# Cross attention of a transformer layer: keys projected transposed and rotated in blocks of four heads, scores on four 32-row tiles, weighing and sums on four 32-column tiles

**Profiler page.** One profiled execution on the slowest core, in us unless ns is written; L12 is line 12 of the kernel. 1 busy time (PEld: TensorE's weight loads), 2 busy tenths in 40 slices (PEclk: granted clock), 3 DMA queues, 4 the chain that ended last, 5 costly groups with the idle time before them and its releaser, 6 DMA issues.

```text
span 258.2 us, 5006 instructions; the slowest of 8 cores (252.1 to 258.2 us)
## 1 busy us (share of the span) xinstructions
PE 230.9 (89%) x1752; PEld 167.9 (65%) x1752; DVE 187.1 (72%) x393; ACT 128.1 (50%) x278; POOL 88.5 (34%) x94
## 2 busy tenths in 40 slices
PE   7728796989999899999989998999999998989980
PEld 6426583868777577787866565666666666867760
DVE  2368373668787888437669799999999868656654
ACT  1246554777788955533565343354453333013671
POOL 6145353310511302110364325186533236000550
PEclk9998799799999999999999999999999999999996
DMA  5999858896877640400000000437993000000001
GB/s 142 273 297 181 197 151 237 153 303 182 217 239 244 188 122 0 162 3 0 3 1 0 3 1 3 156 50 89 158 206 78 0 1 3 0 0 3 0 0 42
DMA packets 16184, 26.39 MB, mean 102 GB/s; under 512 B 1600, under 2 KB 12608, under 8 KB 15904
## 3 DMA queue, kind: packets, MB, share of 16 engines
q1 hardware_dynamic: 13376, 20.04, 28.3%
q0 software_dynamic: 2064, 4.98, 10.3%
q10 hardware_dynamic: 720, 1.05, 1.4%
HBM read 20.83 MB, written 6.55 MB: 106 GB/s over the span
## 4 chain that ended last, share of the span: by engine, by line
PE 68%; DMA 13%; DVE 7%; issue 5%; ACT 4%; POOL 2%; SPq 1%; DVEq 0%; ACTq 0%; POOLq 0%
PE ps L644 14%; PE ps L867 10%; PE ps L847 10%; PE ps L710 5%; DMA scratch_r<-r_sb 4%; PE ps L876 3%; DMA ctx_in<-in_ctx 3%; PE ps L895 3%; PE ps L673 3%; DMA qst<-scratch_q 3%; PE ps L810 3%; PE ps L724 3%; DMA scratch_q<-q_hl 2%; PE ps L954 2%; PE ps L970 2%
## 5 line engine op out<-in xcount | busy, mean ns | idle before, releaser
L1187 ACT ACTIVATE probs<-ps 128x512 f32<-128x512 f32 x64 | 35.7, 600 | 44.1 <-PE ps L847 44.1
L510 POOL TENSOR_TENSOR key<-rot_a,rot_b 128x512 f32<-128x512 f32 x16 | 21.0, 1310 | 82.4 <-DVE rot_b L1302 73.2
L1443 DVE TENSOR_SCALAR probs<-probs 128x512 f32<-128x512 f32 x64 | 42.1, 674 | 8.1 <-ACT probs L1187 7.9
L867 PE MATMUL ps<-probs,val 128*64 128x256 f32 x256 | 34.4, 391 | 0.0
L847 PE MATMUL ps<-q,k_h 64*128 64x256 f32 x256 | 31.3, 303 | 0.8 <-ACT probs L1187 0.8
L847 PEld LDWEIGHTS ps<-q,k_h 64*128 64x128 f32 x256 | 22.0, 185 | 11.8 <-issue 11.4
L644 PE MATMUL ps<-w_hi,c_hi 128*128 128x512 f32 x64 | 29.0, 453 | 0.2 <-DVE w_lo L1270 0.2
L560 POOL TENSOR_TENSOR acc_p<-acc_p,probs 128x512 f32<-128x512 f32 x15 | 19.3, 1289 | 25.9 <-DVE probs L1443 25.9
L1330 DVE CUSTOM_DVE_ANT_0 sc<-ps,bias 128x512 f32<-128x512 f32 x32 | 21.6, 682 | 6.9 <-PE ps L698 6.9
L644 PE MATMUL ps<-w_hi,c_lo 128*128 128x512 f32 x64 | 26.0, 406 | 0.0
L644 PE MATMUL ps<-w_lo,c_hi 128*128 128x512 f32 x64 | 25.7, 401 | 0.0
(11 more groups left out here) (178 smaller groups left out, 469.0 us busy)
## 6 DMA issues: line engine op xcount, KB each, us to landing
scratch_r<-r_sb SPq DMA_DIRECT2D x12, 384.0 KB, 3.0
bias<-scratch_r SPq DMA_DIRECT2D x8, 384.0 KB, 4.0
bias<-scratch_r SPq DMA_DIRECT2D x8, 256.0 KB, 4.1
kst<-k_hl SPq DMA_DIRECT2D x12, 128.0 KB, 5.0
moe_up<-in_upT POOLq DMA_DIRECT2D x4, 352.0 KB, 5.8
ctx_in<-in_ctx SPq DMA_DIRECT2D x4, 256.0 KB, 9.6
stage<-in_xWkv SPq DMA_DIRECT2D x2, 512.0 KB, 10.4
scratch_r<-r_sb SPq DMA_DIRECT2D x4, 256.0 KB, 3.5
```

Source lines behind the costliest of these rows:

```text
L510: pool.tensor_tensor(key[:, i % 2], rot_a[:].rearrange("p h a d -> p h (a d)"), rot_b[:].rearrange("p h a d -> p h (a d)"), ALU.add).then_ ...
L867: mm = pe.matmul(ps[a * XD:(a + 1) * XD, XO_BANKS[p % 2], 0:NQ], val[:, 2 * j + kk, h * XD:(h + 1) * XD], probs_2[:, (2 * d + a) % PROBS, ...
L1187: act.activation(probs_2[:, b % PROBS], ps[:, b % S_RING, :], ACT.Exp, scale=XD ** -0.5).then_inc(exp2_done, 1)
L1443: dve.tensor_scalar(probs_2[:, b % PROBS], probs_2[:, b % PROBS], CLIP_HI, CLIP_LO, ALU.min, ALU.max).then_inc(clip_done, 1)
```

**Timings so far.**

- median of 3 runs: 262.71 us (261.35 to 273.35)
- profiled execution: 260.26 us; span of its slowest core 258.2 us
- busy over the span: PE 230.9 us (89%), DVE 187.1 (72%), ACT 128.1 (50%), POOL 88.5 (34%)
- 100 to 140 us, of 40 us: PE 39.2 busy, DVE 25.1, ACT 19.9, POOL 11.1
- 140 to 200 us (inside the loop of units), of 60 us: PE 59.0 busy, DVE 57.1, ACT 26.5, POOL 28.5
- exponentials of the loop (L1187): 64 of 128x512, 600 ns each
- first and last weighing product (L867): start at 139.6 and 219.3 us
- granted clock of TensorE, 60 to 215 us: 1.00

**Computes.**

```python
# one layer: self attention, cross attention, mixture of experts, each followed by a layer norm
x = _layernorm(x + attn(x))            # 16 heads of 16, relative positions
x = _layernorm(x + xattn(x, ctx_1024)) # the part that changes
x = _layernorm(x + ffn(x))

def _L0_xattn_ref(latents, context, cos, sin, ...):     # heads H = 16 of D = 64
    lat = layer_norm(latents, ln_lat_g, ln_lat_b)
    ctx = layer_norm(context, ln_ctx_g, ln_ctx_b)       # 1024 tokens x 256
    q = (lat @ Wq).reshape(b, n, HEADS, DHEAD).transpose(0, 2, 1, 3)
    k, v = jnp.split(ctx @ Wkv, 2, axis=-1)             # each to b, heads, 1024, 64
    k = apply_rope(k, cos, sin)                         # [k1 cos - k2 sin, k2 cos + k1 sin], k1, k2 of 32
    attn = jnp.einsum('bhnd,bhsd->bhns', q, k) * DHEAD ** (-0.5)
    attn = jax.nn.softmax(jnp.clip(attn, -11.0, 11.0), axis=-1)
    out = jnp.einsum('bhns,bhsd->bhnd', attn, v)
    return out.transpose(0, 2, 1, 3).reshape(b, n, INNER) @ Wo + bo
```

**Patch.** Keys are now projected with the weights as the stationary operand, so that a piece arrives transposed: 128 rows are the same half (32 of 64 dimensions) of four heads, and a piece is four heads by 256 tokens (two such blocks, twelve products of 256 columns). The rotation is two products of 128x512 on VectorE and a subtraction and an addition of 128x256 each on GpSimd; the transposes go. ScalarE copies the high part from SBUF, and GpSimd takes the low part. The loop has 16 units (four heads by 256 keys): 48 score products of 32 rows into four PSUM banks, two exponentials and two clips of 128x1024, 32 weighing products of 32 columns one unit later, and the sums of four heads at once. The values 12 to 15 are projected inside the loop.

```diff
...
+XR = XD // 2
+XG = P // XR
+XQ = XH // XG
+QH = XQ // 2
 PIECES = 2 * CT
+QUARTER = CS // 4
...
 CLIP_HI, CLIP_LO = float(np.exp(CLIP)), float(np.exp(-CLIP))
 JS = CT // 2
-ND = XP * JS
-HPAIRS = XP // 2
-S_RING, PROBS = 3, 8
+ND = XQ * JS
...
     PREP_Q, PREP_K, PREP_V, C_BANKS = (0, 4), (1, 2), (3, 1), (7, 0, 3, 4)
...
+    XS_BANKS, XO_BANKS, Y_BANK, QS_BANK = slice(0, 4), (4, 7), 5, 6
...
+    STEPS = plan(keys={2: (0, 1), 3: (4, 5), 4: (8, 9), 5: (12, 13), 6: (16, 17), 7: (19, 20), 8: (27, 28), 9: (31, 32)},
+                 values={4: (2, 3), 5: (6, 7), 6: (10, 11), 7: (14, 15), 8: (25, 26), 9: (29, 30), 10: (33, 34), 11: (35, 36)})
+
+    SPLIT_STEPS = {0: 0, 1: 1, 4: 2, 8: 3, 12: 4, 16: 5, 20: 6, 23: 7, 31: 8, 35: 9}
+
+    UNITS = {0: 12, 1: 13, 2: 14, 3: 15}
+    Q_UNIT, SUM_UNIT, LAG = 2, 0, 1
...
-    LAG = 2
...
         def keys(i):
 
...
             if i >= 2:
-                pool.wait_ge(kt_mm, i - 1)
-            pool.tensor_tensor(key[:, i % 2], rot_a[:].rearrange("p h a d -> p h (a d)"),
-                               rot_b[:].rearrange("p h a d -> p h (a d)"), ALU.add).then_inc(key_done, 1)
+                pool.wait_ge(khi_done, i - 1)
+                pool.wait_ge(klo_done, i - 1)
+            pool.tensor_tensor(key[:, i % 2, 0], rot_a[:, 0], rot_b[:, 1], ALU.subtract)
+            pool.tensor_tensor(key[:, i % 2, 1], rot_a[:, 1], rot_b[:, 0], ALU.add).then_inc(key_done, 1)
+
+        def low_key(i):
+
+            _, _, _, k_hi, k_lo = kk(i)
...
+                pool.wait_ge(r_mm, N)
+            pool.wait_ge(khi_done, i + 1)
+            pool.tensor_tensor(k_lo, key[:, i % 2], k_hi.bitcast(F32), ALU.subtract).then_inc(klo_done, 1)
...
-                    pool.tensor_tensor(acc_p[:, p % 2], probs_2[:, (b - 2) % PROBS], probs_2[:, b % PROBS], ALU.add).then_inc(accp_done, 1)
+                    pool.wait_ge(den2_mm, p)
                 else:
-                    pool.wait_ge(accp_done, p * ADDS + j - 1)
-                    pool.tensor_tensor(acc_p[:, p % 2], acc_p[:, p % 2], probs_2[:, b % PROBS], ALU.add).then_inc(accp_done, 1)
...
+        def keys(i, chunks=range(KC)):
+
+            half, g, quarter, _, _ = kk(i)
...
+            pe.wait_ge(clo_done, CT // 2 if half else quarter + 1)
+            if i >= 2:
+                pe.wait_ge(rot_done, i - 1)
+            tokens = slice(2 * quarter, 2 * quarter + 2)
+            for c in chunks:
+                for part in range(2):
+                    cols = slice((2 * g + part) * P, (2 * g + part + 1) * P)
+                    for n, (w, a) in enumerate(((w_hi, c_hi), (w_hi, c_lo), (w_lo, c_hi))):
+                        mm = pe.matmul(ps[:, K_BANKS[i % 2], part * QUARTER:(part + 1) * QUARTER], w[:, 0, c, cols], a[:, tokens, c, :],
+                                       start=(c == n == part == 0), stop=(c == KC - 1 and n == 2 and part == 1))
+            if c == KC - 1:
+                mm.then_inc(kk_mm, 1)
+
...
-        def turn_keys(i):
-
-            pe.wait_ge(key_done, i + 1)
...
-            for c in range(HPAIRS):
-                mm = pe.transpose(ps[:, turned_bank(i), c * P:(c + 1) * P], key[:, i % 2, 2 * c:2 * c + 2].rearrange("p a d -> p (a d)"), ident[:])
-            mm.then_inc(kt_mm, 1)
...
-                pe.wait_ge(q2lo_done, p)
-            else:
+            if p == 0:
                 pe.wait_ge(latt_done, KC)
                 pe.wait_ge(wq2_in, 16)
-            for c in range(KC):
-                mm = pe.matmul(ps[:, QD_BANK, 0:NQ], w_q[:, c, p * P:(p + 1) * P], lat_t[:, c, :], start=(c == 0), stop=(c == KC - 1))
+            if p == 1:
+                pe.wait_ge(rot_done, PIECES)
+            if p >= 2:
+                pe.wait_ge(rec_done, 2 * (p - 1))
+            for part in range(2):
+                for c in range(KC):
+                    o = (2 * p + part) * P
+                    mm = pe.matmul(ps[:, queries_bank(p), part * NQ:(part + 1) * NQ], w_q[:, c, o:o + P], lat_t[:, c, :],
+                                   start=(c == 0), stop=(c == KC - 1))
...
         def scores_cross(d):
             p, j = divmod(d, JS)
-            half, pair = divmod(p, HPAIRS)
+            half, g = divmod(p, QH)
             k_hi, k_lo = ((k_h0, k_l0), (k_h1, k_l1))[half]
             if j == 0:
                 pe.wait_ge(q2lo_done, p + 1)
-            pe.wait_ge(klo_done, half * CT + 2 * j + 2)
-            if 2 * d + 1 >= S_RING:
-                pe.wait_ge(exp2_done, 2 * d + 2 - S_RING)
-            for i in SPARE:
-                if SPARE[i] in (2 * d, 2 * d + 1):
-                    pe.wait_ge(vv_done, i + 1)
-            for kk in range(2):
-                keys_at = slice((2 * j + kk) * P, (2 * j + kk + 1) * P)
+            pe.wait_ge(klo_done, p * JS + j + 1)
+            if d:
+                pe.wait_ge(exp2_done, 2 * d)
+            for kk_ in range(2):
+                t = 2 * j + kk_
                 for n, (k_part, part_q) in enumerate(((k_hi, 0), (k_lo, 0), (k_hi, 1))):
-                    for a in range(2):
-                        mine = slice(a * XD, (a + 1) * XD)
-                        mm = pe.matmul(ps[:, (2 * d + a) % S_RING, kk * NQ:(kk + 1) * NQ], k_part[mine, pair, keys_at], q2[mine, p % 2, part_q, :],
-                                       start=(n == 0), stop=(n == 2))
+                    for part in range(2):
+                        for h in range(XG):
+                            mine = slice(h * XR, (h + 1) * XR)
+                            mm = pe.matmul(ps[:, h, kk_ * NQ:(kk_ + 1) * NQ], k_part[mine, 2 * g + part, t * P:(t + 1) * P],
+                                           q2[mine, p % 2, part_q, part, :], start=(n == part == 0), stop=(n == 2 and part == 1))
             mm.then_inc(s2_mm, 1)
...
-                pe.wait_ge(klo_done, min(LATE))
-            for kk in range(2):
-                for a in range(2):
-                    h = 2 * pair + a
-                    mm = pe.matmul(ps[a * XD:(a + 1) * XD, XO_BANKS[p % 2], 0:NQ], val[:, 2 * j + kk, h * XD:(h + 1) * XD],
-                                   probs_2[:, (2 * d + a) % PROBS, kk * NQ:(kk + 1) * NQ], start=(j == kk == 0), stop=(j == JS - 1 and kk == 1))
+                pe.wait_ge(rot_done, PIECES)
+            for kk_ in range(2):
+                for part in range(2):
+                    for h in range(XG):
+                        o = (XG * g + h) * XD + part * XR
+                        mm = pe.matmul(ps[h * XR:(h + 1) * XR, XO_BANKS[p % 2], part * NQ:(part + 1) * NQ], val[:, 2 * j + kk_, o:o + XR],
+                                       probs_2[:, (2 * d + h // 2) % PROBS, h % 2, kk_ * NQ:(kk_ + 1) * NQ],
+                                       start=(j == kk_ == part == 0), stop=(j == JS - 1 and kk_ == part == 1))
             mm.then_inc(pv2_mm, 1)
 
         def sums(p, sources, first=True, last=True):
-            bank, at = sums_place(p)
-
-            for kk in range(2):
-                for a in range(2):
-                    mm = pe.matmul(ps[a * XD:(a + 1) * XD, bank, at:at + NQ], ones[:], sources[a][:, kk * NQ:(kk + 1) * NQ],
-                                   start=(first and kk == 0), stop=(last and kk == 1))
+
+            for kk_ in range(2):
+                for h in range(XG):
+                    mm = pe.matmul(ps[h * XR:(h + 1) * XR, QS_BANK, 0:NQ], ones[:], sources[h // 2][:, h % 2, kk_ * NQ:(kk_ + 1) * NQ],
+                                   start=(first and kk_ == 0), stop=(last and kk_ == 1))
...
                     mm.then_inc(y2_mm, 1)
-
...
                 scores_cross(d)
             if d == ND:
-                pe.wait_ge(q2lo_done, XP)
-                pe.wait_ge(accp_done, XP * ADDS - 1)
-                pe.wait_ge(accd_done, XP * ADDS - 1)
-                sums(XP - 1, (acc_p[:, (XP - 1) % 2], acc_d[:, (XP - 1) % 2]), last=False)
+                pe.wait_ge(rec_done, 2 * (XQ - 1))
+                pe.wait_ge(accp_done, 2 * (XQ * ADDS - 1))
+                pe.wait_ge(accd_done, XQ * ADDS - 1)
+                sums(XQ - 1, (acc_p, acc_d), last=False)
             if d >= LAG:
                 weigh(d - LAG)
-            pieces(UNITS.get(d, ()))
...
+                pe.wait_ge(q2lo_done, p + 1)
...
+                sums(p - 1, (acc_p, acc_d))
+            if j == Q_UNIT and p + 1 < XQ:
                 queries(p + 1)
-            if j == 1 and 0 < p < XP:
-                pe.wait_ge(accp_done, p * ADDS)
-                pe.wait_ge(accd_done, p * ADDS)
-                sums(p - 1, (acc_p[:, (p - 1) % 2], acc_d[:, (p - 1) % 2]))
             if d in PROJECTS:
                 project(PROJECTS[d])
 
...
@@ -1057,29 +1049,30 @@
...
-            act.wait_ge(kt_mm, i + 1)
-            act.copy(k_hi[:, :, t * P:(t + 1) * P], ps[:, turned_bank(i), :].rearrange("p (h k) -> p h k", k=P)).then_inc(khi_done, 1)
+                act.wait_ge(v_mm, 2)
+            if i == CT:
+                act.wait_ge(s_mm, N)
+            act.wait_ge(key_done, i + 1)
```

(68 more changed lines are left out.)

286 lines of the change are left out of this document (122 added, 164 removed).

**Outcome.**

| | before | after |
|---|---|---|
| median of 4 runs, us | 262.03 | 275.77 |
| profiled execution, span of its slowest core | 258.2 | 268.1 |
| TensorE busy, its mean granted clock on that core | 230.9, 0.972 | 222.9, 0.941 |
| VectorE, ScalarE, GpSimd busy | 187.1, 128.1, 88.5 | 169.3, 124.2, 113.1 |
| VectorE busy in 140 to 200 us, of 60 us | 57.1 | 43.8 |

A forecast was written before the change was run, and what follows sets the result against it. The prediction took VectorE to bound the loop, TensorE close behind, and TensorE to bound ahead of it. About -5 us in the loop, -4 ahead and +1 in the drain gave 254 us, range 243 to 267.

The forecast's parts named there:

- 5 in the loop of units: Loop of 16 units: estimated at 75 us against 80 before, about -5 us, as serial order keeps most of VectorE's saving back.
- What bounds the loop: Loop, 140 to 200 us: VectorE, busy 57.1 of 60 us, taken as the bound, with TensorE (59.0) close behind.
- The 80 us of the forecast: Loop of units: the length taken for the kernel before, against which 75 us was estimated after the change.
- Four row tiles at once: Score products in the loop: four 32-row tiles expected to run at once, a little less well than the 64-row pairs.
- The strongest way to the other side: Loop scores: 32-row products not running four at a time, 1.3 us more per unit or 21 us, 270 us total; no separate chance.
- One set of score banks: Loop: unit d+1 waits for both exponentials of unit d; a cycle is at least 3.8 us, 61 us for 16.
- 75 us in all: Loop: estimated total of the 61 us of cycles with queries, sums, projections and four value pieces in between.
- GpSimd has room for the low keys: Low keys, 0.675 us each, about four in the loop, leave VectorE; GpSimd was said to have room for them.
- Ahead of the loop 4 us less: Ahead of the loop, TensorE-bound: four pieces and most transposes less give 4 to 6 us, layer norms keeping some; -4 counted.
- The drain: After the loop: the drain of larger units was forecast to add 1 us.

**Why the prediction was wrong.**

Forecast were 254 us and a gain of 8 us: 5 in the loop of units and 4 ahead of it, less 1 in the drain. The kernel became 3.4% slower. The loop took 88.5 us instead of 89.2, and the stretches ahead of it grew by 9.5 us.

**The main cause.** The prediction counted the work that left TensorE and VectorE, and not what the remaining work does to the stretch ahead of the loop. Rotations of key pieces on VectorE, and GpSimd's operations on the same pieces, now fall into the two layer norms, which took 11.6 us instead of 6.3. With GpSimd's operations on three pieces cut to 8 columns they took 7.8 us, with the rotations and what follows them on GpSimd moved out of the norms 6.3. Of the key and value pieces that had kept TensorE busy there, the values were moved into the loop: from the self attention's projection to the first score it was busy for 11.0 of 19.2 us, before for all of 13.9, and its mean granted clock there was 0.82 instead of 1.00. In the loop, what VectorE saved went into hand-overs (time in which no engine on the chain of waits is seen to wait for anything: 15% of it, before 6%), into waits for GpSimd's additions (9% of it, before 3%) and into a slightly lower clock (0.98 instead of 1.00).

From the last product of the self attention's projection to the last weighing product the kernel takes 107.2 us after the change and 103.1 before. With GpSimd's operations on three pieces cut it took 104.1 us on the cores that lost as much of TensorE's clock as after the change, 102.1 on the one that lost least. The cores of several runs, compared at their different clocks, give an estimate of about 4 us for the clock, nearly the whole loss of this stretch. How it divides between the clock and the drawn-out norms stays open: the one brings the other, and no run kept TensorE busy there.

The other 4.6 us were lost earlier. Of them, 1.9 lie between the last self-attention score and the end of its projection, where the schedule now puts about 1.5 us more products of keys and values, counted in the trace and not tested. The remaining 2.7 us at the very beginning have no shown cause: one suspected wait of 1.67 us was taken away and the time did not move.

**What bounds the loop: wrong.** I read VectorE's 57.1 busy us of 60 as the bound. The chain of waits of the kernel before put 84% of the loop on TensorE. VectorE's busy time in that window fell to 43.8 us and the loop by 0.7 us, counted from its first score, or by 2.8, counted from its first weighing product as the forecast of 5 was. (The 80 us of the forecast had a misread start; by the trace it is 84.1.) A busy engine that is kept busy by arriving work is not yet the one that ends last, and I had not looked at the chain for this stretch.

**Four row tiles at once: right.** Four score products of 32 rows start every 0.117 us, as a pair of 64 rows did every 0.11. The strongest way to the other side that I named, loads taking turns and scores at double cost, did not happen. The Trainium skill, "TensorE: Matmul & The Clock Gate", section on packing small matmuls, says that tiles in different row groups run concurrently, and gives 3.07 times for four of 512 columns; here, at 256 columns, the trace shows four in the time of one pair.

**One set of score banks: the cycle right, the sum too small.** Where no other products stand between them, two units start 3.83 us apart (forecast 3.8). But I took the other products to fit partly into the gaps of this cycle, 75 us in all, and it took 81.4 by the same measure. Queries, sums, projections and values stand between a unit's weighing and the next scores, and units with such products between them start 4.2 to 8.5 us apart on core 5. ScalarE waits 24.7 us for scores (44.2 before, so this wait alone is no sign of the new banks). Leaving out a third of the scores, 7.5 us of TensorE, shortened the loop by about 4 us at the same clock. The same wait put into the kernel before lengthened its loop by 2.7 us, so this cost is real but not the whole.

**GpSimd has room for the low keys: wrong.** It has idle time, but its operations are long, sit in chains and hold up VectorE. In the loop, its additions of probabilities cut to 8 columns shortened VectorE's additions from 2.18 to 1.23 us, removed 8.9 us of ScalarE's waiting, and brought the loop to 84.0 us at the same clock and to 82.4 on the cores whose clock no longer fell. This leaves out work that the kernel before did too, so it prices the collision and not the change. Ahead of the loop VectorE's operations on 2 columns took 0.66 to 0.73 us beside GpSimd's, and 0.16 without. The Trainium skill, "SBUF — State Buffer", section on who interferes with whom, says that VectorE and GpSimd share a pair of ports, which a VectorE instruction with two inputs in SBUF needs and which one of them holds for a whole instruction; the trace agrees, as VectorE's two operations on 2 columns end with GpSimd's to within 0.02 us.

**Ahead of the loop 4 us less: wrong.** I took TensorE as the bound there and its removed work as a gain. It had less to do, but it waited: 6.71 us for the second norm on core 5. Then its clock was low, and it was on the chain of waits again: the eight products of the first queries took 2.75 us, a later group of eight 1.99. I had put the low keys and the new additions on GpSimd at nothing. A key piece costs TensorE 1.4 us at full clock, and rotation and addition on one pair of buffers take 2.92 us where nothing else holds them up. Six pieces pass through this chain after the self attention, two of them formerly within the loop.

Changing the order helped little. At the clock of the kernel after, which took 107.2 to 107.9 us on its cores for the stretch from the projection to the last weighing product, the norms put first gave 106.4 to 106.6, and two pieces moved into the first units of the loop 107.4 on the one core at that clock, as the sums of the loop then stood behind them on GpSimd. The low parts back on VectorE gave 106.8 on one core, 108.3 to 110.1 on the others at lower clocks.

**The drain: right.** 0.9 us more, forecast 1.

**What to carry to other kernels.**

Before crediting an engine's saved time, follow the chain of waits for that stretch; a share of 95% busy named the wrong engine here. When work moves to an idle GpSimd, price it as a link (one piece through both engines, on the buffers there are) and look at which small VectorE operations will run beside it. When work leaves TensorE, look at what it will do in that stretch instead: here it went idle, and its clock fell just ahead of the products that were next on the chain. And compare runs core by core at the same granted clock; a median over cores at two clocks made two orders look equal that differ by about 1 us.

**What the runs showed of the hardware.**

TensorE's granted clock fell where the norms left it without work. On core 5 of the kernel after it was busy for 4.05 us between 120 and 130 us, and from 130 to 140 us the mean granted clock was 0.66, the lower of its levels (1.2 GHz against 2.4) for a part of it. Key products of 256 columns then started 0.21 us apart instead of 0.12, and the eight products of the first queries took 2.75 us, a later group of eight 1.99. In the kernel before TensorE was busy for all of the stretch between projection and first score (13.9 us, core 5), and its granted clock there was 1.00 on all eight cores. A VectorE addition of two SBUF tensors of 1024 columns took 2.18 us beside GpSimd additions of 512 columns and 1.23 when these had 8 columns. I had not expected an operation on 2 columns to take over four times as long.
